# Experts of a mixture-of-experts block computed on pages of routed token slots instead of on all tokens

## What was changed

The experts are computed on slots instead of on all tokens. A slot is one pair of a token and a chosen expert; 4096 x 6 of them, padded so that a page of 128 slots has one expert, make at most 208 pages. Attention is left as it is; only its load queue also writes zeros to the 208 x 128 slots of 1 KB in DRAM, and a table of spare destinations. `experts` then has three stages one after the other. The first goes through 16 units of 256 tokens: both layer norms (the inverse root by three Newton steps on VectorE), routing, and the place of each slot by running counts over the experts; GpSimd writes rows and destinations to the slots by indirect DMA. The second goes through the pages: load, two transposes, gate and up as one product of 352 columns with the weights as the moving operand, two transposes of the hidden features, down as a product of 256 columns, and an indirect DMA that writes each slot's row to its place by token and choice. The expert of a page is read from a table into registers of TensorE. The third goes through 32 tiles of 128 tokens: it loads the six rows of each token, adds them up with their weights, normalises, adds the residual and stores.

```diff
+            n = xs_d.shape[0] // P
+            sp.dma_start(xs_d.rearrange("(n p) d -> p n d", p=P), blank_d.unsqueeze(1).to_broadcast([P, n, D])).then_inc(blank_in, DMA)
+            sp.dma_start(info_d, spare_d).then_inc(blank_in, DMA)
...
+    pages = xs_d.shape[0] // P
+    TG = 2
     G = TG * P
     per_batch = T // G
+    units = batches * per_batch
+    NT = batches * tiles
...
+        def walk(eng, tile):
+            for q in range(-3, 5):
+                tile(0, q)
+            with eng.Fori(1, (pages - 4) // 4) as i:
+                for q in range(1, 5):
+                    tile(i, q)
+            for q in range(1, 6):
+                tile((pages - 4) // 4, q)
...
+            for j in range(2):
+                sp.wait_ge(sent[j], (units // 2) * TG * TOPK * 2 * DMA)
+            with nc.allow_non_contiguous_dma(reason="one word of each slot"):
+                sp.dma_start(owner[0:1, 1:pages + 1], info_d.rearrange("(j p) c -> j p c", p=P)[:, 0:1, 1].rearrange("j p -> p j")).then_inc(owner_in, DMA)
+                sp.dma_start(to[:], info_d.rearrange("(j p) c -> p j c", p=P)[:, :, 0].bitcast(U32)).then_inc(to_in, DMA)
+            def tile(i, q):
+                k = Page(i, q, 3)
+                if k.real:
+                    if k.fifth:
+                        sp.wait_ge(x_t, k.n - 3)
+                    sp.dma_start(xs[:, k.four], xs_d[bass.ds(k.n * P, P)]).then_inc(xs_in[k.four], DMA)
+            walk(sp, tile)
+            for j in range(4):
+                sp.wait_ge(y_out[j], pages // 4 * DMA)
+            for n in range(NT):
+                if n > 1:
+                    sp.wait_ge(done, n - 1)
+                b, t = n // tiles, n % tiles
+                sp.dma_start(y6[:, n % 2], y6_d[n * P * TOPK:(n + 1) * P * TOPK].rearrange("(p k) d -> p k d", k=TOPK)).then_inc(y6_in[n % 2], DMA)
+                if n > 1:
+                    sp.wait_ge(out_done[n % 2], n // 2 * DMA)
+                sp.dma_start(xr[:, n % 2], x1_d[b][:, t]).then_inc(xr_in[n % 2], DMA)
+                if n:
+                    b, t = (n - 1) // tiles, (n - 1) % tiles
+                    sp.wait_ge(done, n)
+                    sp.dma_start(out_d[b][:, t], xr[:, (n - 1) % 2]).then_inc(out_done[(n - 1) % 2], DMA)
...
+            def weights(e):
+                pool.wait_ge(w_hi, 2 * e + 2)
+                pool.tensor_tensor(wgu[1][:, e], raw_gu[:, e % 2], wgu[0][:, e].bitcast(F32), ALU.subtract).then_inc(w_lo, 1)
+                pool.tensor_tensor(wdn[1][:, e], raw_dn[:, e % 2], wdn[0][:, e].bitcast(F32), ALU.subtract).then_inc(w_lo, 1)
+            def send(u):
+                s = u % 2
+                pool.wait_ge(vec, u * FRONT + FRONT)
+                pool.tensor_copy(slot[:, s], slotf[:]).then_inc(info_ok, 1)
+                pool.tensor_copy(info[:, s, :, :, 0], dest[:, TG * u:TG * u + TG]).then_inc(info_ok, 1)
+                pool.tensor_copy(info[:, s, :, :, 1], idx[:, :, 0:TOPK].bitcast(I32)).then_inc(info_ok, 1)
+                pool.wait_ge(info_ok, 3 * u + 3)
+                for t in range(TG):
+                    for k in range(TOPK):
+                        at = bass.IndirectOffsetOnAxis(ap=slot[:, s, t, k:k + 1], axis=0)
+                        pool.indirect_dma_start(xs_d, at, xn[:, s, t], None).then_inc(sent[s], DMA)
+                        at = bass.IndirectOffsetOnAxis(ap=slot[:, s, t, k:k + 1], axis=0)
+                        pool.indirect_dma_start(info_d, at, info[:, s, t, k], None).then_inc(sent[s], DMA)
+            pool.wait_ge(const_in, 7 * DMA)
+            for n in range(units):
+                weights(n)
+                send(n)
+            pool.wait_ge(to_in, DMA)
+            def tile(i, q):
+                k = Page(i, q, -1)
+                if k.real:
+                    pool.wait_ge(y_ok, k.n + 1)
+                    pool.tensor_copy(pick[:, k.four:k.four + 1], to[:, bass.ds(k.n, 1)]).then_inc(pick_ok, 1)
+                    wait_apart(pool, pick_ok, k.n + 1, passed)
+                    at = bass.IndirectOffsetOnAxis(ap=pick[:, k.four:k.four + 1], axis=0)
+                    pool.indirect_dma_start(y6_d, at, y[:, k.four], None).then_inc(y_out[k.four], DMA)
+            walk(pool, tile)
...
+            for u in range(units):
+                weights(u)
+                act.wait_ge(misc, 4 * u + 2)
+                act.activation(xf[:].rearrange("p c n -> p (c n)"), ps_m, ACT.Copy).then_inc(xf_ok, 1)
+                act.wait_ge(vec, u * FRONT + 33)
+                act.activation(lg[:], lg[:], ACT.Exp).then_inc(exp_ok, 1)
+            def tile(i, q):
+                k = Page(i, q, 0)
+                if k.real:
+                    act.wait_ge(h_t, k.n + 1)
+                    if k.third:
+                        act.wait_ge(y_ps, k.n - 1)
+                    act.activation(hT[0][:, k.two], ps_h[:, k.two], ACT.Copy).then_inc(h_hi, 1)
+                k = Page(i, q, 3)
+                if k.real:
+                    act.wait_ge(x_t, k.n + 1)
+                    if k.third:
+                        act.wait_ge(gu_ps, k.n - 1)
+                    act.activation(xT[0][:, k.two], ps_x[:, k.two], ACT.Copy).then_inc(x_hi, 1)
+                k = Page(i, q, 2)
+                if k.real:
+                    act.wait_ge(gu_ps, k.n + 1)
+                    if k.third:
+                        act.wait_ge(h_ok, k.n - 1)
+                    act.activation(silu[:, k.two], ps_gu[:, k.two, 0:F], ACT.Silu).then_inc(silu_ok, 1)
+                k = Page(i, q, -1)
+                if k.real:
+                    act.wait_ge(y_ps, k.n + 1)
+                    if k.fifth:
+                        act.wait_ge(y_out[k.four], k.turn * DMA)
+                    act.activation(y[:, k.four], ps_y[:, k.two], ACT.Copy).then_inc(y_ok, 1)
...
+            def inverse_root(v):
+                bits = rstd[:].bitcast(I32)
+                step(dve.tensor_scalar(var[:], mv[:, :, 1], EPS, None, ALU.add), v + 1)
+                step(dve.tensor_scalar(bits, var[:].bitcast(I32), 1, None, ALU.logical_shift_right), v + 2)
+                step(dve.tensor_scalar(bits, bits, -1, ROOT, ALU.mult, ALU.add), v + 3)
+                for n in range(3):
+                    step(dve.scalar_tensor_tensor(out=half[:], in0=rstd[:], scalar=-0.5, in1=rstd[:], op0=ALU.mult, op1=ALU.mult), v + 4 + 3 * n)
+                    step(dve.tensor_tensor(half[:], half[:], var[:], ALU.mult), v + 5 + 3 * n)
+                    step(dve.scalar_tensor_tensor(out=rstd[:], in0=half[:], scalar=1.5, in1=rstd[:], op0=ALU.add, op1=ALU.mult), v + 6 + 3 * n)
...
+            def front(u):
+                v = u * FRONT
+                s = u % 2
+                dve.wait_ge(misc, 4 * u + 1)
+                rows = ps_m.rearrange("p (t d) -> p t d", d=D)
                 for t in range(TG):
+                    last = dve.bn_stats(stats[:, t], rows[:, t])
                 step(last, v + 1)
                 for t in range(TG):
                     last = dve.bn_aggr(mv[:, t], stats[:, t])
                 step(last, v + 2)
+                inverse_root(v + 2)
+                if u:
+                    dve.wait_ge(x1_out, u * DMA)
                 for t in range(TG):
+                    last = dve.tensor_scalar(x1[:, t], rows[:, t], mv[:, t, 0:1], rstd[:, t:t + 1], ALU.subtract, ALU.mult)
+                step(last, v + 15)
...
+                step(last, v + 39)
+                dve.tensor_reduce(chosen[:], hit[:].rearrange("p t k e -> p t e k"), AX.X, ALU.add).then_inc(vec, 1)
...
+                dve.wait_ge(misc, 4 * u + 4)
+                inner = ps_m[:, 0:TG * E].rearrange("p (t e) -> p t e", e=E)
+                each = ps_m[:, TG * E:2 * TG * E].rearrange("p (t e) -> p t e", e=E)
+                step(dve.tensor_tensor(rank[:], inner, over_experts(count[:]), ALU.add), v + 41)
...
+                step(dve.tensor_tensor(place[:], place[:], later[:], ALU.add), v + 51)
+                step(dve.tensor_tensor(picked[:], hit[:], place[:].unsqueeze(2).to_broadcast([P, TG, TOPK, E]), ALU.mult), v + 52)
+                if u:
+                    dve.wait_ge(info_ok, 3 * u - 2)
+                step(dve.tensor_reduce(slotf[:], picked[:], AX.X, ALU.add), v + 53)
+                step(dve.tensor_scalar(slotf[:], slotf[:], 0.0, float(pages * P - 1), ALU.max, ALU.min), v + 54)
...
+                    dve.wait_ge(h_hi, k.n + 1)
+                    dve.tensor_tensor(hT[1][:, k.two], ps_h[:, k.two], hT[0][:, k.two].bitcast(F32), ALU.subtract).then_inc(h_lo, 1)
+                k = Page(i, q, 3)
+                if k.real:
+                    dve.wait_ge(x_hi, k.n + 1)
+                    dve.tensor_tensor(xT[1][:, k.two], ps_x[:, k.two], xT[0][:, k.two].bitcast(F32), ALU.subtract).then_inc(x_lo, 1)
+                k = Page(i, q, 2)
+                if k.real:
+                    dve.wait_ge(silu_ok, k.n + 1)
+                    if k.third:
+                        dve.wait_ge(h_t, k.n - 1)
```

(263 more changed lines are left out.)

377 lines of the change are left out of this document (110 added, 267 removed).

## The program it belongs to

```python
# x: 4 x 1024 x 256; 16 heads of 128
x = x + _layernorm(_L0_attn_ref(_layernorm(x), ...))   # causal attention and output projection
# _moe_forward on h = _layernorm(x), reshaped to 4096 x 256
logits = h @ gate_w.T
scores = jax.nn.softmax(logits, axis=-1)
topk_w, topk_idx = jax.lax.top_k(scores, K)            # K = 6 of E = 16
cw = jnp.zeros((T, E), jnp.float32)
cw = cw.at[jnp.arange(T)[:, None], topk_idx].add(topk_w)
for e in range(E):
    g = h @ w_gate[e].T                                # 256 -> 176
    u = h @ w_up[e].T
    out = jax.nn.silu(g) * u @ w_down[e].T             # 176 -> 256
    y = y + cw[:, e:e + 1] * out
x = x + _layernorm(y)
```

## The kernel as it stood

| what | value |
|---|---|
| time, median of 3 | 2948.87 us (2947.88 to 2950.63) |
| profiled execution, span | 2944.2 us |
| TensorE busy in the span | 2804.3 us (95%) |
| VectorE, ScalarE, GpSimd busy | 1887.8, 1417.8, 755.6 us |
| first load of the expert stage | issued at 1970 us |
| from 2120 to 2160 us: TensorE, VectorE, ScalarE, GpSimd busy | 40.00, 22.59, 15.06, 2.40 us of 40 |
| granted TensorE clock in that stretch | 1.00 |

### One profiled run, no edit

One profiled execution on the slowest core, in us unless ns is written; L12 is line 12 of the kernel. 1 busy time (PEld: TensorE's weight loads), 2 busy tenths in 40 slices (PEclk: granted clock), 3 DMA queues, 4 the chain that ended last, 5 costly groups with the idle time before them and its releaser, 6 DMA issues. The chain is left out here.

```text
span 2944.2 us, 52493 instructions
## 1 busy us (share of the span) xinstructions
PE 2804.3 (95%) x16110; PEld 2361.6 (80%) x16110; DVE 1887.8 (64%) x4333; ACT 1417.8 (48%) x2997; POOL 755.6 (26%) x919
## 2 busy tenths in 40 slices
PE   7999999999999899999999999966999999999998
PEld 6888888888888788889888988854776776776776
DVE  6666776666667666667766776656554554554554
ACT  4555565555555555555555555532343333333333
POOL 3323333233333333333333333228000000000000
PEclk9999999999999999999999999987999999999999
DMA  2000000100000100000010000013000000000000
GB/s 77 19 15 15 25 19 1 60 16 25 19 15 16 45 26 19 15 15 26 5 44 16 14 25 14 5 62 113 1 22 23 1 22 15 8 22 16 8 15 8
DMA packets 40082, 68.19 MB, mean 23 GB/s; under 512 B 3920, under 2 KB 17680, under 8 KB 39312
## 3 DMA queue, kind: packets, MB, share of 16 engines
q1 hardware_dynamic: 39824, 65.30, 7.0%
HBM read 56.90 MB, written 8.39 MB: 22 GB/s over the span
## 5 line engine op out<-in xcount | busy, mean ns | idle before, releaser
L296 POOL TENSOR_SCALAR prob<-prob,rtotal 128x1024 f32<-128x1024 f32 (+7 forms) x512 | 385.5, 753 | 1270.0 <-DVE rtotal L470 1270.0
L525 DVE TENSOR_TENSOR pTl<-ps_t,pTh 128x512 fp32r<-128x512 f32 (+3 forms) x768 | 407.8, 551 | 107.4 <-ACT pTh L399 91.3
L354 ACT ACTIVATE prob<-ps_s,least 128x1024 f32<-128x1024 f32 (+7 forms) x512 | 377.6, 737 | 109.0 <-DVE least L465 108.8
L465 DVE CUSTOM_DVE_ANT_0 ps_s<-ps_s,mask 128x1024 f32<-128x1024 f32 (+7 forms) x512 | 388.2, 758 | 26.6 <-PE ps_s L599 22.3
L399 ACT ACTIVATE pTh<-ps_t 128x512 fp32r<-128x512 f32 (+3 forms) x768 | 347.5, 490 | 71.7 <-PE ps_t L649 71.7
L649 PE MATMUL ps_t<-ident,prob 128*128 128x128 f32 x2304 | 347.0, 277 | 32.4 <-POOL prob L296 18.2
L1036 DVE TENSOR_TENSOR hTl<-hid,hTh 128x512 fp32r<-128x512 f32 x178 | 138.2, 777 | 358.4 <-ACT hTh L915 358.4
L611 PE MATMUL ps_w<-pTl,vh 128*128 128x256 f32 (+1 forms) x1280 | 359.3, 281 | 0.0
L611 PE MATMUL ps_w<-pTh,vh 128*128 128x256 f32 (+1 forms) x1280 | 353.4, 276 | 6.0 <-DVE pTl L525 5.9
L611 PE MATMUL ps_w<-pTh,vl 128*128 128x256 f32 (+1 forms) x1280 | 359.1, 281 | 0.0
L649 PEld LDWEIGHTS ps_t<-ident,prob 128*128 128x128 f32 x2304 | 260.5, 141 | 86.9 <-DVE pTl L525 41.2
(11 more groups left out here) (126 smaller groups left out, 5989.9 us busy)
## 6 DMA issues: line engine op xcount, KB each, us to landing
w_raw<-in_wqk SPq DMA_DIRECT2D x64, 256.0 KB, 3.3
e_raw<-in_moe SPq DMA_DIRECT2D x22, 384.0 KB, 3.1
wv_raw<-in_wv SPq DMA_DIRECT2D x32, 256.0 KB, 3.0
wo_raw<-in_wo SPq DMA_DIRECT2D x32, 256.0 KB, 2.7
attn<-projected SPq DMA_DIRECT2D x9, 512.0 KB, 4.2
res<-in_attn_query SPq DMA_DIRECT2D x9, 512.0 KB, 4.0
x<-in_attn_query SPq DMA_DIRECT2D x4, 1024.0 KB, 7.0
projected<-acc SPq DMA_DIRECT2D x4, 1024.0 KB, 4.8
```

The source lines that it names most:

```text
L296: pool.tensor_scalar(e, e, rtotal[:, r % 4:r % 4 + 1], 1.0, ALU.mult, ALU.mult).then_inc(prob_ok, 1)
L354: act.activation(prob[:, r % 4, 0:nb * n].rearrange("p (b n) -> p b n", b=nb), ps_s[:, r % 2, 0:nb, 0:n], ACT.Exp, bias=least[:, r % 4:r % ...
L465: dve.tensor_tensor_reduce(sc, sc, mask[:, T - nb * n:].rearrange("p (b n) -> p b n", b=nb), 1.0, HUGE, ALU.add, ALU.min, least[:, r % 4:r ...
L525: dve.tensor_tensor(lo, src, hi.bitcast(F32), ALU.subtract).then_inc(tr_lo, 1)
```

## Expected

Three stages in a row after attention, GpSimd pacing routing: 1971 us attention, 50 fill, 576 and 31 routing, 520 pages, 210 combination, 3358 us; about 30 us for first loads and hand-overs gives 3390 us, range 3150 to 3720 us.

## On the chip

New time over old: 1.1178, so slower.

The changed kernel takes 3295.95 us (3294.81 to 3296.79), against 2948.38 us for the kernel before: a ratio of 1.1178, 95% interval 1.1162 to 1.1194. The profiled execution spans 3293.4 us.

The account below looks back on a forecast made before the run.

Parts of the forecast that it names:

- the 30 us set aside for first loads and hand-overs: Whole kernel: about 30 us added to the sum for the first loads and the hand-overs between stages.
- Routing is paced by GpSimd's indirect DMAs: Routing stage: GpSimd sets the pace, 16 x 36 = 576 us plus 31 us; VectorE's chain about 28 us.
- An indirect DMA costs GpSimd 1.3 us: Routing, 24 indirect transfers a unit: 1.3 us each, an estimate; upper bound 1.9 us from a 64 KB load.
- Pages take 2.5 us each, 520 us: Page stage, 208 pages: TensorE 2.2 us, ScalarE 1.9 us, scatter and register work beside; 2.5 us taken, 520 us.
- Combination: 32 tiles of 6.5 us, 210 us: Last stage: a dozen dependent VectorE steps of about 0.5 us per tile, little overlap; 6.5 us, 210 us.
- The fill of 27 MB holds the load queue for up to 180 us: Load queue near the start: held up to 180 us, about 60 us of work already in; 50 us put.
- The strongest way to a faster kernel: Stages after attention: near-free scatters, hidden fill; 16 x 20, 208 x 2.05, 32 x 5 us; ends 2877 us; faster 0.05.

## Afterwards

### Why the forecast of a slower kernel came out right, and which terms were off

The forecast was 3390 us, with 3150 to 3720 us as its range; measured were 3296 us, 11.8% slower than before. The main cause of the outcome is that routing and combination stand alone on the path: 582 us of routing, in which TensorE has 77 us of work in 543, and 207 us of combination, in which it has none. Their counterparts in the kernel before ran beside TensorE's dense products, which kept it busy in 885 of the last 908 us; what sets the pace of routing, 374 us of indirect DMAs on GpSimd, is new work. The products on routed slots take 460.7 us where the whole expert stage took 974.0, so 513 us are won. Lost are 582.4 + 206.7, 18.6 us of hand-over between routing and pages and 54.8 us of attention, together 862.5 us. The difference of 349 us is that of the two profiled executions; the medians differ by 348 us.

The forecast came out 94 us high: 59 us in the pages, 25 us in routing, 11 us in the 30 us set aside for first loads and hand-overs, and 3 us in combination, less 5 us by which attention lost more than was put.

- *Routing is paced by GpSimd's indirect DMAs, 36 us for each of 16 units and 31 us more for the last, with VectorE's chain of 54 steps at about 28 us just under it.* The mechanism is right. The unit is 34.1 us, and the stage 582 us where 607 were put. With the scatter of the rows taken out, 12 of 24 indirect DMAs in a unit, so that the pages computed on zeros, the kernel took 3200.8 us, 95 us less, because a unit then stops at VectorE's 28.4 us. With VectorE's chain cut from 54 to 42 steps instead it took 3294.4 us, as good as nothing less, because VectorE then only waits longer for the scatters. So neither of the two is worth its own length when it is taken away: 15 us of scatters a unit gave 5.7 us of it.
- *An indirect DMA costs GpSimd 1.3 us, put under the 1.9 us in which a load of 64 KB lands.* It is 1.26 us from one to the next, but that was luck. The time to landing does not set this price: a scatter of rows lands 2.4 us after its issue in the median, and GpSimd is held for 0.975 us and 0.30 us more to the next.
- *Pages take 2.5 us each, 520 us.* This term was mis-sized the most. TensorE's own work had been put at 2.2 us, and 0.3 us were added for the scatter and the register work. The page took 2.21 us, 461 us in all, so the 0.3 us were not there: GpSimd's copy and scatter need about 2.03 us a page and stay hidden, though with little to spare, as TensorE needs 2.11 us from page to page.
- *Combination: 32 tiles of 6.5 us, 210 us.* 6.21 us a tile, 207 us with the first load.
- *The fill of 27 MB holds the load queue for up to 180 us, the first two heads give 60 us of work, and the cost was put at 50 us.* It cost 55 us, but the size came partly by luck. The queue was held for 92 us, about half of the bound, which had been scaled up from loads of 1 MB that take 7.0 us each. TensorE ran out of work 57 us into the kernel, and GpSimd waited 54.5 us for the next weights. With the fill issued from ScalarE's queue, and nothing else changed, the kernel took 3246.1 us, 50 us less. The transfer goes on during attention in that run too, at 283 to 374 GB/s through the first 100 us, so it is the place in the queue that cost the time, not the traffic. The Trainium skill says in "DMA: Bandwidth & Descriptors", section "Issuing engines are not separate DMA queues", that starting DMAs from several engines only saves the sequencer's time to initiate them, which is usually small. Here that time was not small: the issue behind the fill took 86.21 us in the load queue, and 0.62 us with the fill in ScalarE's. The same page of the Trainium skill, section "Queues, rings and completion order", has each DMA engine take turns between the queues it has work for. This run agrees: loads issued beside the fill landed after about 10 us, with the fill still under way.
- *The strongest way to a faster kernel was that scatters cost next to nothing and a unit takes 20 us.* Not near: with half of them gone the unit is still 28.4 us, and with a shorter chain too, 27.0 us, where the kernel took 3176.0 us, 7.6% slower than before.

What stays open: whether routing could run beside attention or beside the pages was not tried, so how much of the 582 us an overlapped order would take off the path is not shown.

### What to carry to other kernels

Count the work that was free because it ran beside the engine that sets the pace: here 513 us were won on the products, and 863 us of formerly hidden or new work came onto the path. Where two chains are within a few microseconds of each other, removing work from the longer one gains only the distance to the other (5.7 us a unit here for 15 us of scatters), and removing work from the shorter one gains next to nothing (1.6 us in all). A large transfer belongs in a queue that no urgent load shares.

### What the runs showed of the hardware that was not expected

- An indirect DMA of 128 rows costs GpSimd the same whether a row has 1 KB or 8 bytes: 187.2 and 187.1 us for 192 of each, 0.975 us for one, and 0.3 us to the next.

```profile
L956 POOL DMA_INDIRECT sorted<-shared,slot x192 | 187.2, 975 | 58.1 <-issue 53.7 <-POOL info L951 4.5
L958 POOL DMA_INDIRECT whose<-info,slot x192 | 187.1, 975 | 58.5 <-issue 58.5
```

- In the run with half the scatters and the shorter chain, a VectorE copy of 12 elements in each of 128 partitions took 2.61 us while GpSimd subtracted weights; in the run with half the scatters alone, clear of the subtraction, it took 0.17 us. In the changed kernel two VectorE steps of 128x256 took 2.08 us together beside the subtraction, where they took 0.89 us clear of it with half the scatters. The Trainium skill, page "SBUF — State Buffer", section "SBUF: two separate sides", says that some VectorE operations share a pair of ports with GpSimd, and that the one that starts first holds it for its whole instruction. The trace agrees, and shows the copy held over two instructions of GpSimd in a row: it ends at 2299.19 us, the second of them at 2299.16.
- The hand-over to the pages costs 18.6 us, nearly all of it while one load of 104 KB in words of 4 bytes is under way, which stands ahead of the first page in the load queue. The transfers by the DMA view of the changed kernel, with KB and microseconds to landing:

```profile
shared<-parts SPq DMA_DIRECT2D x32, 768.0 KB, 4.5
...
to<-whose SPq DMA_DIRECT2D x1, 104.0 KB, 17.5
```

It takes 17.5 us, where 768 KB in long rows take 4.5 us. From 2610 to 2626 us the DMA engines are nearly always over 90% busy; 26,928 packets of under 512 bytes pass between 2607 and 2627 us, at 7 to 11 GB/s for most of it, and the first page lands 17.3 us after its issue, where a page takes 2.0 us in the median. No run moved this load, so what that would give back is not shown.
